# Softmax edge loops with the maxima scanned a turn earlier, halved weighing, transposed one-hot tiles from broadcast rows, and plain compares from PSUM

### What does this kernel compute?

```python
# layer 0 (alpha: 8 heads) and layer 2 (a: 1 head)
alpha = jax.nn.leaky_relu(s[src] + s[dst], NEG_SLOPE)
m = jax.ops.segment_max(alpha, dst, num_segments=N)
e = jnp.exp(alpha - m[dst])
denom = jax.ops.segment_sum(e, dst, num_segments=N)
a = e / denom[dst]
msg = Vh[src] * a[:, :, None]
attn = jax.ops.segment_sum(msg, dst, num_segments=N)
...
# layer 3
msg = xw[src] * norm[:, None]
agg = jax.ops.segment_sum(msg, dst, num_segments=N)
```

### What does the change do?

In the softmax loops, VectorE's first two scans and the tile tops of batch j+2 (`tile_maxima`) move from the start of the next turn to the end of turn j; the second half of the chain (`all_maxima`) stands between the first and the second addition of the turn, and the later steps move forward by an addition or more. In e0 the weighing is done in two halves, its factors are read from a copy of the exponents that ScalarE writes to PSUM, and the sums of the first four tiles wait for the first half only. In e0 the transposed one-hot tiles are no longer made on TensorE: rows of node numbers are written to DRAM in the preparation, each turn's 1024 numbers are broadcast to 128 partitions by DMA (BF16, 256 KB a turn), and ScalarE forms the tiles with an Abs and a Relu over 1024 columns. `dst_side` stands one tile later, `turn_val` ahead of `delta`. The difference tile `apart` is BF16. In e3 VectorE's compare reads the node numbers (0 to 127) from PSUM instead of SBUF.

```diff
...
@@ -150,6 +150,7 @@
         table2 = scratch("table2", (N_PAD, ROW2))
         table3 = scratch("table3", (N_PAD, D))
         restart_line = scratch("restart_line", (GROUPS * P, FLAGS), BF16)
+        node_line = scratch("node_line", (GROUPS * P * P,), BF16)
 
         banks = top.enter_context(nc.psum_tensor("banks", [P, 8, 512], F32))
 
@@ -214,6 +215,8 @@
             valid = sb(st, "valid", [P, 2, STEPS])
             key = sb(st, "key", [P, GROUPS * P + 2])
             restart = sb(st, "restart", [P, GROUPS, FLAGS], BF16)
+            where = sb(st, "where", [P, GROUPS * P])
+            where_row = sb(st, "where_row", [P, GROUPS, P], BF16)
             first_key = sb(st, "first_key", [P, STEPS])
             last_key = sb(st, "last_key", [P, 1 + STEPS])
             own_key = sb(st, "own_key", [P, 2, BATCHES])
...
@@ -305,6 +310,7 @@
                     dve.wait_ge(idx_dve, now)
 
                     step(v.scalar_tensor_tensor(halves(key[:, 1:1 + STEPS]), banks[:, 2:4, 0:HALF], 1.0, halves(valid[:, 1, :]), ALU.add, ALU.mult), "key")
+                    step(v.tensor_copy(where[:, 0:STEPS], dst_loc[:, :]), "where")
                     row_stats_of(16, 32)
                     dve.wait_ge(picked, 3)
                     v.tensor_copy(halves(src_idx), banks[:, 4:6, 0:HALF]).then_inc(src_kept, 1)
@@ -314,6 +320,9 @@
                         last = v.tensor_scalar(restart[:, 3 * bank:3 * bank + groups, :], banks[:, bank, 0:groups * FLAGS].rearrange("p (g e) -> p g e", g=groups),
                                                0.0, -BIG, ALU.not_equal, ALU.mult)
                     last.then_inc(restart_ready, 1)
+                    dve.wait_ge(where_turned, 1)
+                    v.tensor_copy(where_row[:, 0:3, :], banks[:, 3, 0:3 * P].rearrange("p (g e) -> p g e", g=3))
+                    v.tensor_copy(where_row[:, 3:GROUPS, :], banks[:, 2, 0:(GROUPS - 3) * P].rearrange("p (g e) -> p g e", g=GROUPS - 3)).then_inc(where_ready, 1)
                     row_stats_of(32, NB // 4 * 4)
                     for b in range(NB // 4 * 4, NB):
                         v.bn_stats(stats[:, b, :], X[:, b, :])
@@ -365,7 +374,10 @@
 
                     sp.wait_ge(restart_ready, 1)
                     sp.dma_start(restart_line.rearrange("(g p) e -> p g e", p=P), restart[:, :, :]).then_inc(restart_out, 16)
+                    sp.wait_ge(where_ready, 1)
+                    sp.dma_start(node_line.rearrange("(g p e) -> p g e", p=P, e=P), where_row[:, :, :]).then_inc(where_out, 16)
                     sp.wait_ge(restart_out, 16)
+                    sp.wait_ge(where_out, 16)
                     sp.wait_ge(x_in, 16)
                     sp.wait_ge(bias_in, 16)
 
@@ -394,6 +406,13 @@
                         for s_, shift in enumerate((1, 0, 2)):
                             last = nc.tensor.matmul(to, key[:, shift + g * P:shift + (g + 1) * P], change[:, s_, :], start=(s_ == 0), stop=(s_ == 2))
                     last.then_inc(changes, 1)
+                    pe.wait_ge(idx_dve, at["where"])
+                    for g in range(3):
+                        nc.tensor.transpose(banks[:, 3, g * P:(g + 1) * P], where[:, g * P:(g + 1) * P], ident)
+                    pe.wait_ge(restart_ready, 1)
+                    for g in range(3, GROUPS):
+                        last = nc.tensor.transpose(banks[:, 2, (g - 3) * P:(g - 2) * P], where[:, g * P:(g + 1) * P], ident)
+                    last.then_inc(where_turned, 1)
                     pe.wait_ge(src_kept, 1)
                     for row, bank in ((0, 4), (P - 1, 6)):
                         for h in range(2):
@@ -707,7 +726,7 @@
                 rows = sb(st, f"{tag}_rows", [P, RING, G, ring_w])
                 stage = sb(st, f"{tag}_stage", [P, RING, G], I32)
                 hot = sb(st, f"{tag}_hot", [P, RING, G, P])
-                apart = sb(st, f"{tag}_apart", [P, G, P])
+                apart = sb(st, f"{tag}_apart", [P, G, P], BF16)
                 restart = sb(st, f"{tag}_restart", [GH, 2, FLAGS], BF16)
                 maxes = sb(st, f"{tag}_maxes", [GH, P])
                 tops = sb(st, f"{tag}_tops", [GH, NEIGHBOURS])
@@ -720,6 +739,8 @@
                 ends = sb(st, f"{tag}_ends", [P, RING, 2, heads])
                 if many:
                     hotT = sb(st, f"{tag}_hotT", [P, G, P])
+                    node_rows_in = sb(st, f"{tag}_node_rows", [P, 2, G, P], BF16)
+                    apartT = sb(st, f"{tag}_apartT", [P, G, P], BF16)
                     at_dst = sb(st, f"{tag}_at_dst", [P, GH])
                 else:
                     weight = sb(st, f"{tag}_weight", [P, RING, G])
@@ -731,10 +752,11 @@
                      "staged", "apart_ready", "hot_ready", "val_ready", "val_turned", "scan_fwd", "scan_ready", "max_turned", "leaky_ready",
                      "power_ready", "ends_ready", "exp_ready", "tops_ready", "tops_spread", "carry_ready", "scan_on_ready", "weighted", "delta_ready", "scale_ready", "scaled", "summed_tile", "added", "logit_ready"))
                 if many:
-                    hotT_psum, hotT_ready, dst_scores, sums_ready, own_ready = (sem(f"{tag}_{n}") for n in (
-                        "hotT_psum", "hotT_ready", "dst_scores", "sums_ready", "own_ready"))
+                    apartT_ready, hotT_ready, dst_scores, sums_ready, own_ready = (sem(f"{tag}_{n}") for n in (
+                        "apartT_ready", "hotT_ready", "dst_scores", "sums_ready", "own_ready"))
+                    node_rows_ready = [sem(f"{tag}_node_rows_in{u}") for u in range(2)]
                 scan_psum = banks[0:GH, 0, 0:P]
-                spread_psum = banks[:, 1, 0:NEIGHBOURS]
+                spread_psum = banks[:, 0, P:P + NEIGHBOURS]
                 carry_psum = spread_psum[0:GH, :]
                 DST_AT, MAX_AT = 0, 128
                 leads = ident[0:GH, :] if many else const_("lead")[0:G * HEADS, :]
@@ -755,12 +777,31 @@
                             flags = restart_line[bass.ds(n * G, G), :].unsqueeze(1).broadcast_to([G, heads, FLAGS])
                             sp.dma_start(restart[:, u, :], flags).then_inc(restart_in[u], 16)
 
-                        turns(nc, SP_ENGINE, lambda j, r: load(j, r % 2))
-                        sp.wait_ge(restart_in[0], 16 * (BATCHES // 2))
-                        sp.wait_ge(restart_in[1], 16 * (BATCHES // 2))
+                        def load_rows(n, u):
+                            sp.wait_ge(apartT_ready, free(n))
+                            sp.sem_inc(carriers, 1)
+                            sp.dma_start(node_rows_in[:, u, :, :].rearrange("p q e -> p (q e)"),
+                                         node_line[bass.ds(n * SLOTS, SLOTS)].partition_broadcast(P)).then_inc(node_rows_ready[u], 16)
+
+                        def batch(j, r):
+                            if many and inside(j + 2):
+                                load_rows(j + 2, r % 2)
+                            load(j, r % 2)
+
+                        if many:
+                            load_rows(0, 0)
+                            load_rows(1, 1)
+                        turns(nc, SP_ENGINE, batch)
+                        for u in range(2):
+                            sp.wait_ge(restart_in[u], 16 * (BATCHES // 2))
+                            if many:
+                                sp.wait_ge(node_rows_ready[u], 16 * (BATCHES // 2))
 
                     @blk.scalar
                     def _(act):
+                        if many:
+                            act.sem_inc(apartT_ready, 2)
+
                         def one_hot(n, u):
 
 
@@ -772,12 +813,16 @@
                             act.wait_ge(apart_ready, n + 1)
                             nc.scalar.activation(hot[:, u, :, :], apart[:, :, :], ACT.Relu, bias=ones[:, 0:1], scale=-1.0).then_inc(hot_ready, 1)
 
-                        def keep_hotT(n):
-                            for g in range(G // 4):
-                                act.wait_ge(hotT_psum, n * (G // 4) + g + 1)
-                                if later(n):
-                                    act.wait_ge(dst_scores, n)
-                                nc.scalar.copy(hotT[:, 4 * g:4 * g + 4, :], banks[:, 6, :].rearrange("p (q e) -> p q e", q=4)).then_inc(hotT_ready, 1)
+                        def one_hotT(n, w):
+
+                            act.wait_ge(node_rows_ready[w], (n - w) * 8 + 16)
+                            if later(n):
+                                act.wait_ge(hotT_ready, n)
+                            nc.scalar.activation(apartT[:, :, :], node_rows_in[:, w, :, :], ACT.Abs, bias=const_("minus_p")).then_inc(apartT_ready, 1)
+                            act.wait_ge(apartT_ready, ready(n))
+                            if later(n):
+                                act.wait_ge(dst_scores, n)
+                            nc.scalar.activation(hotT[:, :, :], apartT[:, :, :], ACT.Relu, bias=ones[:, 0:1], scale=-1.0).then_inc(hotT_ready, 1)
 
                         def own_logit(n):
 
```

(145 more changed lines are left out.)

### What did one profiled run look like?

How to read it: one execution, slowest core, us unless ns; L and a number is a source line. 1 busy time by engine, 2 the same in 40 slices (tenths; PEclk the granted TensorE clock), 3 DMA queues, 4 the chain that set the end, 5 groups by cost and what they waited for, 6 DMA issues and landing times. The chain is left out here.

```text
span 6636.0 us, 87214 instructions
## 1 busy us (share of the span) xinstructions
PE 4199.2 (63%) x15493; PEld 2836.7 (43%) x15494; DVE 3413.0 (51%) x8848; ACT 1756.5 (26%) x5140; POOL 3468.0 (52%) x3433
## 2 busy tenths in 40 slices
PE   7688888888889645555555655556545555455553
PEld 4455555555574433334343533344333432222221
DVE  6456655665671455555555544445444634343435
ACT  1233333333353500000000644444444300000000
POOL 0255555555510166666665255555555266666773
PEclk9766666666689766676767876766777766666676
DMA  2122222222220133333332222232222132333332
GB/s 80 57 72 71 70 71 71 72 70 72 70 56 7 39 97 93 92 92 90 95 93 72 68 73 80 74 81 77 76 77 77 51 94 85 89 89 89 88 91 87
DMA packets 330296, 505.58 MB, mean 76 GB/s; under 512 B 82093, under 2 KB 235770, under 8 KB 330234
## 3 DMA queue, kind: packets, MB, share of 16 engines
q0 software_dynamic: 146432, 386.15, 21.4%
q1 hardware_dynamic: 183802, 118.79, 6.4%
HBM read 475.29 MB, written 29.36 MB: 76 GB/s over the span
## 5 line engine op out<-in xcount | busy, mean ns | idle before, releaser
L656 POOL DMA_INDIRECT e_rows<-table,e_stage x3328 | 3405.0, 1023 | 2325.0 <-issue 1102.1
L686 PE MATMUL banks<-e_rows,e_hot 128*128 128x273 f32 (+2 forms) x4992 | 1791.1, 495 | 1213.5 <-issue 670.0
L693 DVE TENSOR_TENSOR acc<-acc,banks 128x273 f32 (+3 forms) x3328 | 1303.1, 392 | 1887.3 <-PE banks L686 681.2
L686 PEld LDWEIGHTS banks<-e_rows,e_hot 128*128 128x128 f32 x4992 | 1070.9, 258 | 1755.8 <-issue 888.5
L686 PE MATMUL banks<-e_rows,e_weighted_hot 128*128 128x257 f32 x1664 | 638.9, 528 | 30.0 <-issue 21.5
L770 ACT ACTIVATE e_apart<-const,dst_loc 128x128 f32<-128x128 f32 x1664 | 507.5, 388 | 0.1
L686 PEld LDWEIGHTS banks<-e_rows,e_weighted_hot 128*128 128x128 f32 x1664 | 387.8, 258 | 135.4 <-issue 67.6
L667 ACT COPY e_stage<-src_idx 128x8 int32 (+1 forms) x416 | 80.9, 197 | 1194.1 <-DMA e_rows<-table,e_stage 1145.1
L1196 ACT COPY e_scaledT<-banks 99x384 f32<-99x384 f32 x104 | 49.8, 479 | 1276.5 <-PE banks L1232 781.9
L875 PE MATMUL banks<-reach,const 64*128 (+1 forms) x416 | 104.9, 329 | 417.2 <-DVE e_tops L992 215.9
L875 PEld LDWEIGHTS banks<-reach,const 64*128 64x128 f32 x416 | 84.1, 251 | 525.1 <-issue 516.6
(11 more groups left out here) (218 smaller groups left out, 4890.7 us busy)
## 6 DMA issues: line engine op xcount, KB each, us to landing
e_edge_in<-in_edge_attr SPq DMA_DIRECT2D x832, 80.0 KB
e_rows<-table,e_stage POOLq DMA_INDIRECT x3328
table<-n_row SPq DMA_DIRECT2D x49, 132.0 KB, 1.7
table<-n_row SPq DMA_DIRECT2D x49, 129.0 KB, 2.3
X<-in_x SPq DMA_DIRECT2D x1, 6272.0 KB, 23.2
values<-table SPq DMA_DIRECT2D x49, 128.0 KB, 2.0
table<-n_row SPq DMA_DIRECT2D x49, 128.0 KB, 1.7
out<-X SPq DMA_DIRECT2D x12, 512.0 KB
```

Source lines behind the costliest of these rows:

```text
L656: nc.gpsimd.indirect_dma_start(out=rows[:, u, q, 0:width], out_offset=None, in_=table, in_offset=bass.IndirectOffsetOnAxis(ap=stage[:, u, ...
L686: nc.tensor.matmul(banks[:, 2 + q % 4, 0:width], onehot, rows, start=True, stop=True).then_inc(summed_tile, 1)
L693: nc.vector.tensor_tensor(at, at, banks[:, 2 + q % 4, 0:width], ALU.add).then_inc(added, 1)
```

### How fast was the old version?

| | us |
|---|---|
| median of 3 runs | 6629.12 (6598.34 to 6632.99) |
| profiled execution, its own time | 6637.78 |
| its span | 6636.0 |

### What was expected?

The prediction took TensorE to set e0's pace and GpSimd's gathers to limit e2 and e3. Savings of 270 us in e0, 145 in e2 and 35 in e3 sum to 450 us, giving 6180 us, likely 5960 to 6430 us.

### Faster or slower?

Run time went up by 0.53%.

The changed kernel takes 6662.61 us (median of 11 runs, 6644.37 to 6672.54), the kernel before 6627.2 us (11 runs). The ratio is 1.0053, with a 95% interval of 1.0038 to 1.0068: half a per cent slower, where 6180 us were forecast. The profiled execution has a span of 6648.8 us.

A forecast was written before the change was run, and what follows sets the result against it.

The forecast's parts named there:

- e3: The last edge loop: the compare from SBUF was thought to delay gathers, up to 0.55 us a turn; 35 us credited.
- The failed step in e0: In e0, 3.0 us of transposes and 1.1 us of weighing leave TensorE's turn; 2.6 us credited, 270 us in all.
- The failed step in e2: In e2, earlier tile tops cut TensorE's 4.1 us wait before the spreading; 1.4 us a turn credited, 145 us in all.
- the added broadcast of 256 KB a turn: In e0, the DMA broadcast of node numbers should stay hidden; no time was charged for it.
- the strongest case that was named for a slower time: In e0, ScalarE's two added 1.15 us passes put 1.4 us a turn on the path: about 6775 us; chance of slower 0.09.

### Why was the prediction wrong?

The change was forecast to save 450 us, 270 of them in e0, 145 in e2 and 35 in e3. It saved about 40 us in e0 and lost more in the other two loops. The traces of all runs give each loop with and without its part of the change, one execution each:

| us | old code | new code | difference of the means |
|---|---|---|---|
| e0 | 2056.9, 2038.4 | 2025.1, 2001.3, 1997.6 | -40 |
| e2 | 1557.8, 1572.2, 1567.4, 1586.7 | 1587.6, 1640.2, 1644.7 | +53 |
| e3 | 1306.4, 1292.8, 1296.4, 1309.6 | 1326.4, 1343.4, 1337.6, 1335.7 | +34 |

By timed runs: with the change in e0 alone the kernel is 0.74% faster than before, with the compare of e3 alone 0.72% slower, and with all but that compare 0.58% slower, which leaves the new order of e2 to lose what e0 gained and more. The parts do not add up to the whole, though: with the compare too it is 0.53% slower, so that its cost does not show there. The main cause of the outcome is that in e0 the 2.6 us a turn that were credited did come off (6.08 to 3.52 us from `take_max` to the first sum), but TensorE's following stretch, with the same work in it, took 2.3 us longer (9.42 to 11.73 us), so that little was left to set against what the new order in e2 and the compare in e3 cost.

**The failed step in e0: time taken off TensorE's turn was counted as if the rest of the turn kept its length.** The prediction let TensorE set the pace, took off 3.0 us of transposes and waits and 1.1 us of the weighing, and credited 2.6 us of both. A turn, 500 to 1800 us, cut at VectorE's `take_max` and at TensorE's first sum behind the weighing (means of 83 to 88 turns):

| | `take_max` to first sum, us | first sum to next `take_max`, us | granted clock in the latter |
|---|---|---|---|
| kernel before | 6.08 | 9.42 | 0.683 |
| kernel before, transposes left out | 5.36 | 10.15 | 0.573 |
| whole change | 3.52 | 11.73 | 0.551 |
| whole change, eight idle transposes a turn | 3.59 | 11.63 | 0.672 |
| whole change, tile 3 added ahead of `take_max` | 3.44 | 10.81 | 0.703 |

In the first part the weighing gave 1.07 us (2.28 to 1.21 us for the half that is waited for) and the steps ahead of it 0.34 us. The transposes and their waits gave 1.16 us and not 3.0: the first sum now starts 0.13 us behind the weighing, where it had been 1.29 us; the rest of them had run while TensorE had to wait for VectorE anyway. That the three come to the credited 2.6 us is in part luck. In the second part TensorE does the same as before (five sums, the spreading, `dst_side`, the transposing of the maxima), and its growth by 2.3 us is the term that the prediction put at nothing.

The transposes alone show it: with them and their copies left out of the kernel before, the kernel took 6610.13 us against 6606.65 us (ratio 1.0003). The first part of the turn became 0.72 us shorter and the second 0.73 us longer; a wait for the weighing of 1.8 us a turn (115.1 us in 65 turns) appeared, and the sums and `dst_side` took 85 us longer in 1000 us. TensorE was busy for 82% of e0, and taking 2.0 us of its 15.4 us a turn away was worth nothing.

**The granted clock of TensorE fell as work was taken off it.** It was 0.67 in e0 before, 0.63 with the transposes left out, 0.55 with the whole change, and 0.67 again with eight idle transposes a turn added to the whole change; the sums followed, with 599, 643, 682 and 608 ns. Its two levels in the rows are 0.50 and 1.00 (1.2 and 2.4 GHz), and the longer sums are the same matmuls at a lower mean clock. The Trainium skill, "TensorE: Matmul & The Clock Gate", Part 1, says that the throttled state is the default and that activity releases it; the trace agrees in direction, since the idle transposes alone raised 0.55 to 0.67. It was not the amount of work alone: with tile 3 added ahead of `take_max` and no work added, when TensorE's wait for the bank was gone, the clock was 0.68.

What the clock by itself costs e0 was not separated. Length times clock of the second part is the same before and after (9.42 at 0.683 and 11.73 at 0.551 both give 6.4 to 6.5), as if the clock alone had stretched it. But with the idle transposes, which stand behind the transposing of the maxima, the clock there was 0.672 again and the part took 11.63 us all the same. So the longer part is measured, and the clock as its cause is argued and not shown.

**What more e0 could give.** In the changed order `take_max`, for which VectorE waits 5.1 us a turn, stands in front of the addition of tile 3, and TensorE's sum of tile 7 needs that PSUM bank. With this one addition moved ahead in both softmax loops, the kernel took 6532.77 us (ratio 0.9893), against 6639.21 us for the changed kernel with only e3's compare put back, on the same chip; e0 fell to 1929.0 us. The chain was then still not short: 2.0 us a turn of a new wait, for `value`, remained.

**The failed step in e2: a third of TensorE's idle time before the spreading of the tops was counted as time of the turn.** The prediction took 1.4 us off for the 4.1 us a turn that TensorE stood there. The tile tops did arrive earlier, and that idle time fell from 298.5 us to 49.1 us in 1000 us. But the idle time before the sums rose from 16.2 to 317.1 us, so the wait was moved and not taken away; GpSimd's wait for TensorE stayed at 222 us (225 before). That e2's part costs time is shown by two kernels that differ in it alone: the change in e0 alone took 6558.1 us (ten runs, 6515.6 to 6592.7), the whole change but e3's compare 6639.21 us (six runs, 6626.3 to 6642.4). How much it costs is uncertain: the same new code took 1587.6 us in one trace, 1 us above the longest of the old code, and 1640.2 and 1644.7 us in two others, where the turns settle at 14.6 us. The earlier addition of tile 3 left e2 at 1592.6 us. What sets e2's turn was not isolated.

**In e3 the size and the sign failed, the shorter gathers came.** The prediction held that the compare from SBUF delays the gathers, that up to 0.55 us a turn returns without it, and credited 35 us. The gathers became shorter, 945 instead of 1023 ns, once the compare no longer read two operands from SBUF. But the compare from PSUM alone made e3 1335.7 us long (1301 us in the mean of the old code) and the kernel 0.72% slower. In 800 us GpSimd saves 41 us on 521 gathers and waits 74 us longer for TensorE (133.6 instead of 59.5 us). That covers why nothing was gained; why the loop became longer is open. The compare takes the same time (1219 ns), and TensorE's sums do not explain it: they take 527 ns in this run and 527 ns with the change in e0 alone, whose e3, with the compare from SBUF, took 1309.6 us.

**What held:** the added broadcast of 256 KB a turn stayed hidden (no wait of TensorE, VectorE or ScalarE in e0 names it; the DMA share rose from 0.27 to 0.32), and so did ScalarE's two added passes, the strongest case that was named for a slower time: TensorE does not wait for their result, and ScalarE still stands idle for 466.8 of 1000 us before the exponents.

### What carries over to other kernels?

Work taken off a busy engine is worth only the part that the next step waits for (here 1.2 of 3.0 us a turn), and what stays on the engine need not keep its length (here 2.3 us more). Before crediting such work, cut a turn at the starts that hand over from one engine to the next, and leave the work out in one run to see whether the time moves. When a wait vanishes, look for it at the engine's next wait; e2's 298.5 us were back as 317.1 us one group further on. In a loop where an engine takes its additions in program order, an instruction that waits long should not stand ahead of one that frees another engine's buffer: one moved line took 1.6% off the changed kernel's time, by the traces in e0 alone (2025.1 to 1929.0 us).

### What did the runs show of the hardware?

A gather on GpSimd takes 0.95 us, but 1.93 us (kernel before, begun at 1011.71 us) and 2.72 us (transposes left out) when it begins while VectorE weighs with both operands in SBUF. In the kernel before, 76 gathers between 500 and 1800 us begin so, and all of them end 0.8 us behind the weighing; in the kernel after, with one operand in PSUM, 164 begin during a weighing and take 945 ns in the mean. The mean of all gathers in e0 fell from 1099 to 953 ns and in e3 from 1023 to 945 ns. The Trainium skill, "SBUF — State Buffer", section "Who interferes with whom", says that a VectorE instruction with two SBUF inputs contends with a GpSimd instruction that reads SBUF, since the second input comes through a shared interface; these rows agree. The VectorE operation itself gains nothing from PSUM: two weighings of 1209 ns take longer than one of 2285 ns, and the compare takes 1219 ns either way.
